# Six buffers for a weight stream, and another order of transposes and stores, in an attention and feed-forward kernel on eight cores

### What does this kernel compute?

```python
# attention, B=16, T=2048, E=1024
q = X @ Wq.T + bq;  k = X @ Wk.T + bk;  v = X @ Wv.T + bv
scores = einsum('bie,bje->bij', q, k) / sqrt(E)
scores = where(j > i, -inf, scores)
attn = softmax(scores, axis=-2)              # over i, the query axis
x = layernorm(X + einsum('bij,bje->bie', attn, v))

# feed-forward, hidden 4096
act_quant(x):    scale = 127 / max|x| of the token;  clip(round(x*scale), -128, 127) / scale
weight_quant(w): scale = 1 / mean|w|;                clip(round(w*scale), -1, 1) / scale
h = act_quant(x) @ weight_quant(w1).T
h = silu(depthwise_conv1d(h, conv_w, conv_b))  # 3 taps along the tokens
x = layernorm(x + act_quant(h) @ weight_quant(w2).T)
```

### Which lines change?

From step 16 on (stream tile 48) the stream turns through six buffers instead of four. The two new ones lie where the transposed x tiles `xTst` were, whose last cast GpSimd makes in step 15. In each step TensorE makes the product with the values before the transposes, no longer behind them. GpSimd issues the store of transposed rows at once behind its layer norm scalars, ahead of the ternary tile's store, the cast and the store of the normalised rows.

```diff
@@ -158,6 +158,9 @@
     bvb = ar.put("bvb", [128, E], F32)
     bvb_end = ar.off
     w8 = [ar.put(f"w8_{i}", [128, E], FP8) for i in range(2)]
+    Wst_x = [mem.nc.alloc_sbuf_tensor_at(f"Wst_x{i}", [128, E], F32,
+                                         offset=mem.base + OB + (154 + 4 * i) * KB)
+             for i in range(2)]
     ar = area(80, 104)
     ws_in_P = [ar.put(f"ws_in_P{i}", [128, E], F32) for i in range(6)]
     wload = Wst + ws_in_P
@@ -302,7 +305,14 @@
              for t in range(len(STREAM) + 1)]
     N_ACT = [sum(k == "A" and e == "ACT" for k, _, e in STREAM[:t])
              for t in range(len(STREAM) + 1)]
-    B_SLOT = [t % 4 for t, item in enumerate(STREAM) if item[0] == "B"]
+    RING6 = 3 * NT
+    RING = [t % 4 if t < RING6 else (t - RING6 + 4) % 6 for t in range(len(STREAM))]
+    FILLS = [(4 if slot < 4 else 2) + RING[:t].count(slot) + 1
+             for t, slot in enumerate(RING)]
+    B_SLOT = [RING[t] for t, item in enumerate(STREAM) if item[0] == "B"]
+
+    def stream_tile(t):
+        return wload[RING[t]] if RING[t] < 4 else Wst_x[RING[t] - 4]
     MEAN1_STEP = 12
 
     def ternary_in(J):
@@ -426,16 +436,19 @@
             kind, k, _ = STREAM[t]
             if t < 4:
                 sp.wait_ge(wvcast_done, 5 + t)
+            elif RING6 <= t < RING6 + 2:
+                sp.wait_ge(xcastp_done, NT)
             else:
-                before = STREAM[t - 4]
+                back = t - (4 if t < RING6 else 6)
+                before = STREAM[back]
                 if before[0] == "B":
                     sp.wait_ge(w8_done, before[1] + 1)
                 elif before[2] == "DVE":
-                    sp.wait_ge(abs_dve, N_DVE[t - 3])
+                    sp.wait_ge(abs_dve, N_DVE[back + 1])
                 else:
-                    sp.wait_ge(abs_act, N_ACT[t - 3])
+                    sp.wait_ge(abs_act, N_ACT[back + 1])
             src = w2_src(k - 32) if kind == "A" and k >= 32 else w1_src(k)
-            sp.dma_start(out=Wst[t % 4][:], in_=src).then_inc(wl_in[t % 4], 16)
+            sp.dma_start(out=stream_tile(t)[:], in_=src).then_inc(wl_in[RING[t]], 16)
 
         for f in range(ECH):
             load_w(2 * f, wk_d[f * 128:(f + 1) * 128, :])
@@ -678,10 +691,10 @@
                     project_beta(a)
             if J == MEAN1_STEP + 1:
                 weight_sum(0, VK_BANK[("M", 0, 0)])
+            if J % NT:
+                attend(J - 1)
             if J >= 3:
                 xq_transposes(J - 3)
-            if J % NT:
-                attend(J - 1)
             if J % NT == NT - 1:
                 attend(J)
         xq_transposes(NJ - 3)
@@ -990,13 +1003,13 @@
         def magnitudes(t):
             kind, k, eng = STREAM[t]
             if kind == "A" and eng == "DVE":
-                dve.wait_ge(wl_in[t % 4], 16 * (4 + t // 4 + 1))
-                dve.tensor_reduce(out=pap[:, k:k + 1], in_=Wst[t % 4][:], axis=AX,
+                dve.wait_ge(wl_in[RING[t]], 16 * FILLS[t])
+                dve.tensor_reduce(out=pap[:, k:k + 1], in_=stream_tile(t)[:], axis=AX,
                                   op=ALU.add, apply_absolute_value=True
                                   ).then_inc(abs_dve, 1)
 
         def make_ternary(k):
-            tile = Wst[B_SLOT[k]]
+            tile = wload[B_SLOT[k]] if B_SLOT[k] < 4 else Wst_x[B_SLOT[k] - 4]
             dve.wait_ge(w1mag_done, k + 1)
             dve.tensor_scalar(out=tile[:], in0=tile[:], scalar1=MAGIC - 1.0,
                               scalar2=MAGIC + 1.0, op0=ALU.max, op1=ALU.min
@@ -1383,13 +1396,13 @@
 
         def stream_item(t):
             kind, k, eng = STREAM[t]
-            tile = Wst[t % 4]
+            tile = stream_tile(t)
             if kind == "A" and eng == "ACT":
-                act.wait_ge(wl_in[t % 4], 16 * (4 + t // 4 + 1))
+                act.wait_ge(wl_in[RING[t]], 16 * FILLS[t])
                 act.activation(out=tile[:], in_=tile[:], func=AF.Abs,
                                accum_out=pap[:, k:k + 1]).then_inc(abs_act, 1)
             elif kind == "B":
-                act.wait_ge(wl_in[t % 4], 16 * (4 + t // 4 + 1))
+                act.wait_ge(wl_in[RING[t]], 16 * FILLS[t])
                 act.wait_ge(rwb_done, 1)
                 act.activation(out=tile[:], in_=tile[:], func=AF.Identity,
                                scale=rwb[:, 0:1], bias=magicc[:, 0:1]
@@ -1577,14 +1590,14 @@
         for J in range(NJ):
             if J >= 2:
                 ln1_scalars(J - 2)
+            if J >= 5:
+                store_xqT(J - 5)
             if J and ternary_in(J - 1):
                 store_w8(ternary_in(J - 1)[1])
             if J < NT:
                 cast_xT(NT + J)
             if J >= 2:
                 store_xln(J - 2)
-            if J >= 5:
-                store_xqT(J - 5)
             if ternary_in(J):
                 store_w8(ternary_in(J)[0])
         ln1_scalars(NJ - 2)
```

### What did one profiled run look like?

How to read it: one execution, slowest core, us unless ns; L and a number is a source line. 1 busy time by engine, 2 the same in 40 slices (tenths; PEclk the granted TensorE clock), 3 DMA queues, 4 the chain that set the end, 5 groups by cost and what they waited for, 6 DMA issues and landing times.

```text
span 1712.8 us, 30242 instructions; the slowest of 8 cores (1695.7 to 1712.8 us)
## 1 busy us (share of the span) xinstructions
PE 1508.5 (88%) x7416; PEld 674.1 (39%) x7416; DVE 1330.9 (78%) x2593; ACT 921.2 (54%) x1396; POOL 423.0 (25%) x803
## 2 busy tenths in 40 slices
PE   5899989899988797669999999999999999999886
PEld 2444444344433343224434434334434334334332
DVE  1267666567766568999999999989989989989954
ACT  5255554456654339985555555545545546546533
POOL 0112221222221122332233323324314313311101
PEclk9899999999998777879999999999999999999998
DMA  9856666546655854450111101101101101101101
GB/s 293 277 182 214 217 215 197 182 162 208 206 173 177 262 183 131 159 173 1 42 34 50 50 25 50 50 26 50 50 25 50 50 26 50 51 1 50 50 25 50
DMA packets 54717, 191.30 MB, mean 112 GB/s; under 512 B 6800, under 2 KB 6800, under 8 KB 54032
## 3 DMA queue, kind: packets, MB, share of 16 engines
q1 hardware_dynamic: 45840, 160.00, 29.4%
q0 software_dynamic: 8704, 29.37, 4.9%
HBM read 143.20 MB, written 46.14 MB: 111 GB/s over the span
## 4 chain that ended last, share of the span: by engine, by line
DVE 35%; PE 28%; issue 21%; ACT 6%; DMA 5%; DVEq 3%; POOL 1%; SPq 1%; ACTq 0%; POOLq 0%
DVE F_y L1125 7%; PE bank L605 6%; PE bank L760 6%; DVE F_y L1135 6%; DVE F_u L1207 4%; PE bank L543 4%; PE bank L724 4%; PE bank L589 3%; DVE F_Mn L1156 3%; PE bank L554 3%; ACT F_g L1450 2%; DVE F_hs L1115 2%; DVE F_bst L1232 2%; ACT W2st L1422 2%; DMA xTst_s<-xt 2%
## 5 line engine op out<-in xcount | busy, mean ns | idle before, releaser
L760 PE MATMUL bank<-W2q,F_g 128*128 128x512 fp8e4 x2048 | 493.9, 383 | 50.3 <-DVE F_xt L1222 32.5
L724 PE MATMUL bank<-F_xq,W1q 128*128 128x512 bf16 x2048 | 504.9, 392 | 23.9 <-DVE F_hs L1115 23.9
L760 PEld LDWEIGHTS bank<-W2q,F_g 128*128 128x128 bf16 x2048 | 198.2, 98 | 311.5 <-issue 92.3
L724 PEld LDWEIGHTS bank<-F_xq,W1q 128*128 128x128 fp8e4 x2048 | 204.1, 101 | 289.1 <-issue 86.6
L1450 ACT ACTIVATE F_g<-F_y,cbc 128x512 bf16<-128x512 f32 x256 | 184.0, 719 | 234.6 <-DVE F_y L1135 229.5
L1438 ACT ACTIVATE F_y<-F_hs,taps 128x512 f32<-128x512 f32 x256 | 184.4, 720 | 163.3 <-DVE F_hs L1115 84.2
L1115 DVE TENSOR_TENSOR F_hs<-bank,F_m 128x512 f32<-128x512 f32 x256 | 175.4, 685 | 62.6 <-PE bank L724 51.2
L1612 POOL COPY F_carry<-F_hs 128x2 f32<-128x2 f32 x224 | 140.5, 627 | 210.1 <-DVE F_hs L1115 210.1
L1135 DVE SCALAR_TENSOR_TENSOR F_y<-F_hs,taps,F_y 128x512 f32<-128x512 f32 (+1 forms) x256 | 190.2, 743 | 0.9
L1125 DVE SCALAR_TENSOR_TENSOR F_y<-F_hs,taps,F_y 128x512 f32<-128x512 f32 (+1 forms) x256 | 189.5, 740 | 0.0
L1606 POOL COPY F_hs<-F_carry 128x2 f32<-128x2 f32 x256 | 108.2, 424 | 299.6 <-DVE F_y L1135 299.6
(11 more groups left out here) (133 smaller groups left out, 1421.3 us busy)
## 6 DMA issues: line engine op xcount, KB each, us to landing
Wst<-w1t SPq DMA_DIRECT2D x64, 512.0 KB, 7.9
xr<-x SPq DMA_DIRECT2D x32, 512.0 KB, 4.6
s_xln<-xln POOLq DMA_DIRECT2D x32, 512.0 KB, 3.7
Wst<-w2t SPq DMA_DIRECT2D x32, 512.0 KB, 7.9
W2st<-w2t SPq DMA_DIRECT2D x32, 512.0 KB, 3.3
F_xt<-s_xln SPq DMA_DIRECT2D x32, 512.0 KB, 4.7
out<-F_xt SPq DMA_DIRECT2D x32, 512.0 KB, 2.9
xTst<-xt SPq DMA_DIRECT2D x24, 512.0 KB, 6.4
```

The source lines that it names most:

```text
L724: mm = pe.matmul(out=B[4 + n % 3][:].rearrange("p (j t) -> p j t", t=128), lhsT=W1q[:, s // 8, e8, (s % 8) * 128:(s % 8 + 1) * 128], rhs=F ...
L760: return pe.matmul(out=B[i][:], lhsT=g[:, cs, t0:t0 + 128], rhs=W2q[:, cs, (i % 2) * 512:(i % 2 + 1) * 512], start=(cs == 0), stop=(cs == ...
```

### How fast was the old version?

| what | before |
|---|---|
| time of the kernel, median of 3 runs | 1789.37 us (1717.29 to 1898.59) |
| time of the profiled execution | 1714.38 us |
| its span, slowest core (core 2) | 1712.8 us (cores: 1695.7 to 1712.8) |
| busy: PE, DVE, ACT, POOL | 88%, 78%, 54%, 25% |
| 180 to 300 us: PE busy, granted clock | 109.03 of 120 us, 0.99 |
| 480 to 540 us: PE busy, granted clock | 51.30 of 60 us, 0.94 |
| 540 to 600 us: PE busy, granted clock, DMA share | 43.70 of 60 us, 0.78, 0.78 |
| 600 to 660 us: PE busy, granted clock, DMA share | 50.27 of 60 us, 0.76, 0.47 |
| median landing time of a stream tile (w1) | 7.9 us |

### What happened to the run time?

Faster: a run takes 1.6% less time than it did.

The time after is 1691.21 us (median of 4 runs, 1687.60 to 1692.78). The base of the comparison is the undisturbed runs of the kernel before, of 1717.3 us, and not its median of 1789.37 us, which holds disturbed ones. The ratio is 0.9842, with a 95% interval of 0.9824 to 0.9860; this is 27 us, 1.6% faster.

What follows compares the result with a forecast made beforehand. A loop between TensorE and VectorE was taken to set the pace in the 32 attention steps. From 1717 us undisturbed, 10 to 14 us (order), 5 (stores) and nothing (buffers), 16 in all, gave 1701 us; range 1680 to 1735.

Steps and rivals of the forecast that it cites:

- The term that failed: Attention steps, product with the values moved ahead of the transposes on TensorE: 10 to 14 us gained.
- the steps before add less: Attention steps before 340 us: they add less than the 16.0 us of integer tile waits between 340 and 620 us.
- a third to a half of wait and transposes: Attention steps: of 29 us, 16.0 of wait and about 13 of transposes, 10 to 14 us are gained.
- what sets the pace: Attention steps: a loop in which VectorE, after the product, adds the residual, takes maxima, empties a value bank; TensorE goes on.
- the transposes' own 0.45 us: Eight transposes before the product: VectorE gets it earlier by their 0.45 us, times 29, about 13 us.
- The stores: Store of transposed rows issued first, starting before ScalarE's wait for the late stream tile: 5 us gained.
- The six buffers: SyncE's in-order queue, stream loads behind the load of x: 1 us, less waiting at step 16, so nothing.
- The way to the other side: ScalarE stands still until the product ends, up to 1.5 us later in 29 steps: about 1745 us; chance of slower 0.06.

### Why was the prediction right, and which terms were mis-sized?

**What was right.** I had forecast 1701 us, 0.9% faster, in a range of 1680 to 1735; the kernel took 1691 us and was 1.6% faster. The direction held, but the gain was over half as large again as forecast, and a range of 55 us took that in. The ranking of the three parts held too: with the product with the values moved ahead of the transposes alone, the kernel was 22.7 us faster (ratio 0.9868); with the stores of transposed rows moved ahead alone, 6.5 us (0.9962); with six stream buffers alone, nothing (0.9995). Both orders without the six buffers gave the whole 27 us (0.9841).

**The main cause.** TensorE makes the product with the values ahead of the transposes: alone, this gave 22.7 of the 27 us. Before, TensorE waited at the transposes for VectorE's integer tile, 23.6 us in 20 waits on one core, with the product queued behind, whose operands were mostly ready (moved ahead, it waited 5.8 us in all for its scaled values). With the product first those waits are gone: when it is over, the tile is there. On the median core TensorE then had 8.6 us less idle time in the attention steps (55.9 to 47.3 us), and the same matmuls took 12.9 us less (457.7 to 444.8 us), about 7 of them because its clock stood at the lower of two levels, 1.2 and not 2.4 GHz, for 25.6 and not 39.3 us. In one step the wait was 1.23 us, and the six matmuls behind it took 2.20 us at a granted clock of 0.76; with the product first they took 1.46 us at 1.00, with no wait ahead of them.

**The term that failed: 10 to 14 us for this order, where it measured 22.7.** Three things were wrong in it.

- I read the waits from 340 to 620 us (16.0 us) and took it that the steps before add less. By the ends of the steps, 13 of the 26 us of lead in the traces are made by the end of step 15, at about 345 us. The waits for the tile are indeed shorter there (6.5 us on the median core in steps 2 to 15, 9.0 in steps 29 to 31 alone), but with this order alone the early steps gained 14 us and the last three nothing: there the time came back at the late stream tile. How much wait there is in a stage did not say what its removal would gain.
- I took a third to a half of wait and transposes for real. Of the 23.6 us of waiting, 18.0 came back as other waits on that core, where TensorE's idle time fell only from 52.6 to 48.4 us. TensorE's wait for VectorE to empty a value bank, which I had taken for what sets the pace, stayed (23.6 and 25.0 us). What I had left out is the clock. The busy time for the same matmuls fell from 456.4 to 443.0 us on that core, and the granted clock rose from 0.96 to 0.98 of 2.4 GHz. The records of its clock hold two levels there, 1.2 and 2.4 GHz, and sum up to 37.5 us at the lower level in the 509 us before and 20.5 in the 491 us with the product first; work done in those 17 us takes twice the time, which is about 8.5 of the 13.4 us. The rest of the busy time is not explained. In the traces of three kernels with the transposes ahead the median core spent 38 to 39 us of this stretch at 1.2 GHz, in four with the product ahead 20 to 26 us. So the clock goes with the order on TensorE in every kernel; that the waits alone bring it down was not tried. The Trainium skill, in "TensorE: Matmul & The Clock Gate", Part 1, says that "the default state is throttled, and activity releases the throttle"; these traces agree, with 39 us at 1.2 GHz where TensorE stood idle for 56 us, and 26 us where it stood for 47.
- I counted the transposes' own 0.45 us in each of 29 steps, 13 us, as part of what leaves the path. How much of the gain is from there stays open. Done twice ahead of the product, they made the kernel only 1.4 us slower (-1.5 to 4.1), but the mean of the eight cores' spans 7.0 us longer (1715.6 and 1708.6 us); done twice behind it, the kernel gained as much as without (0.9870 and 0.9868), and the mean of the cores lost 1.2 us, within the spread of the runs.

**The stores: 5 us forecast, 6.5 measured.** This step held. ScalarE came to its copy of transposed rows and found the last store from that buffer in flight, since the store had been issued behind one that had to wait for a late stream tile: a wait of 7.31 us. With the store ahead this wait is gone, and the stream tile is no earlier (waits of 11.02 and 10.76 us). In the trace the lead over before grows by 5.2 us from step 23 on, 3.5 of them in steps 30 and 31.

**The six buffers: nothing forecast, nothing measured.** The queue of SyncE issues in order. It waited 233.3 us for the buffer of x and 11.5 us for a free stream buffer; after the change 231.4 us and none. With six buffers alone the ratio was 0.9995 (0.9980 to 1.0010). A load that stands behind a load that can't start gains nothing from a free buffer.

**The way to the other side** was that ScalarE, which takes the transposed rows first in a step, stands still until the product is over. Its price was not added up as it was put: 1.5 us in 29 steps is 43 us, and with the gain lost that makes 1760 us and not 1745, which is the sum with the gain kept; either lies outside the stated range. This wait came, but as 6.2 us in 3 waits from 340 to 620 us, far less than 1.5 us in each step, and on an engine that is busy for 55% of the span. What it cost by itself was not measured; the order as a whole gained 22.7 us.

### What carries over to other kernels?

When a short operation on an in-order engine waits for another engine and a longer one behind it is ready, put the ready one first: the wait is then covered. Size it stage by stage, since a removed wait can come back at the next late transfer, and look at the granted clock as well as the idle time, since the same matmuls may take less time once the engine stops less. Before adding buffers, look at which wait the issuing queue stands in; another buffer helps only if it is the one for that buffer. And when a small change is judged by the slowest of eight cores, look at the mean of the cores too: here one showed 1.4 us and the other 7.0.

### What did the hardware show that I had not expected?

- More of what the order on TensorE brought appeared as its busy time (457.7 to 444.8 us for the same matmuls on the median core) than as idle time (55.9 to 47.3 us). A granted clock of 0.76 over 7.05 us stood right behind a wait of 1.23 us.
- Eight more transposes in each of 29 steps, 0.45 us each time and 13 us in all, lengthened the kernel by 1.4 us (-1.5 to 4.1) ahead of the product, and the mean of the cores by 7.0 us. With the product first the ratio to before was 0.9870 with them and 0.9868 without.
- In the profile of the kernel before, two of the eight cores, 2 and 3, had a granted clock of 0.81 from 660 to 740 us while the others had 0.95 to 1.00 with the same program.
